# Another order of the calls of two attention layers on TensorE, ScalarE and VectorE

### What is the reference?

```python
DIM, DEPTH, HEADS, DIM_HEAD, WINDOW = 128, 2, 8, 64, 64
def _layer(x, wqkv, qs, ksc, wo, lg, lb, w1, b1, w2, b2):
    h = shift_token(x)
    q, k, v = jnp.split(h @ wqkv, 3, axis=-1)           # then to heads
    q = l2norm(q) * qs
    k = l2norm(k) * ksc
    q, k = rotary_xpos(q, k)
    o = local_attention(q, k, v)                        # window of 64, looks one window back
    x = x + o @ wo
    h = shift_token(x)
    h = (h - h.mean(-1)) / jnp.sqrt(h.var(-1) + 1e-05) * lg + lb
    a, g = jnp.split(h @ w1 + b1, 2, axis=-1)
    return x + (a * jax.nn.gelu(g, approximate=False)) @ w2 + b2
```

### Which lines change?

The calls of the two layers are put in another order on PE, ScalarE and VectorE. In the first layer v is projected ahead of q and k of the third tile, `turn` of the second and third tile come one after the other and their scores follow in a row, the three `mix` move together, and `project_h` and `project_x` of all tiles stand ahead of the hidden products. On VectorE the second tile is rotated before the first is normalised, and the second layer's first rotation comes before the last two `finish`. The second layer is ordered in a similar way, with its third tile's scores after the first tile's `turn_p`. Fillers move; there are seven in each layer, as before. Two things go with it: `project_x` waits for its own copy of the output, and `scale_last` has a semaphore of its own. No operation and no operand is changed.

```diff
--- before.py
+++ after.py
@@ -1450,13 +1450,13 @@
         norm_done = sig("norm_done", NCF)
         qkT_copy, exped, pT_copy, oT_copy = (
             sig("qkT_copy", 2 * NCF), sig("exped", NCF), sig("pT_copy", NCF), sig("oT_copy", NCF))
-        log_var, r_var, scaled, gelu_done, out_copy = (sig("log_var", NCF), sig("r_var", NCF), sig("scaled", NCF),
+        log_var, r_var, scaled, gelu_done, out_copy = (sig("log_var", NCF), sig("r_var", NCF), sig("scaled", NCF - 1),
                                                        sig("gelu_done", 3 * NCF), sig("out_copy", NCF))
         shifted, rot, q_sum, norm_steps, q_norm = (sig("shifted", 2 * NCF), sig("rot", 6 * NCF), sig("q_sum", NCF),
                                                    sig("norm_steps", NCF), sig("q_norm", NCF))
         maxed, lowered, r_den, o_norm = (sig(n, NCF) for n in ("maxed", "lowered", "r_den", "o_norm"))
-        stat, var_done, normed, mid, x_done = (
-            sig("stat", NCF), sig("var_done", NCF), sig("normed", NCF), sig("mid", 3 * NCF), sig("x_done", NCF))
+        stat, scaled_last, var_done, normed, mid, x_done = (
+            sig("stat", NCF), sig("scaled_last"), sig("var_done", NCF), sig("normed", NCF), sig("mid", 3 * NCF), sig("x_done", NCF))
         rot_sum, skip_sum = sig("rot_sum", NCF), sig("skip_sum")
         x_out = ctx.enter_context(nc.semaphore("d_x_out"))
 
@@ -1577,6 +1577,7 @@
 
                     wo, = weights(layer, "wo")
                     x, cols = residual[layer], slice(c * C + 1, (c + 1) * C + 1)
+                    pe.wait_ge(oT_copy.sem, at(oT_copy, layer, c + 1))
                     if layer + 1 < LAYERS:
                         for m in range(AP2):
                             nc.tensor.matmul(x_new(c), wo[:, m, :], oT[:, m, cols], start=False, stop=False, skip_group_check=True)
@@ -1599,7 +1600,10 @@
 
                     w1, = weights(layer, "w1")
                     out, done = ((hid_a, a_mm), (hid_g, g_mm))[half]
-                    pe.wait_ge(scaled.sem, at(scaled, layer, c + 1))
+                    if c + 1 < NCF:
+                        pe.wait_ge(scaled.sem, at(scaled, layer, c + 1))
+                    else:
+                        pe.wait_ge(scaled_last.sem, at(scaled_last, layer))
                     for m in range(3):
                         mm = nc.tensor.matmul(out(c, m)[0:HM[m]], w1[:, half, m * P:m * P + HM[m]], hn[:, tile(c)], start=True, stop=True)
                     mm.then_inc(done.sem, 1)
@@ -1623,101 +1627,101 @@
 
                 run_c[0](pe)
                 project_qk(0, 0)
+                project_v(0, 1)
                 project_qk(0, 1)
-                project_qk(0, 2)
-                project_v(0, 1)
                 project_v(0, 2)
                 project_v(0, 3)
                 project_v(0, 4)
                 project_v(0, 5)
+                project_qk(0, 2)
                 turn(0, 0)
+                start_x(0)
                 score(0, 0)
-                start_x(0)
-                keep_busy(0)
                 keep_busy(0)
                 keep_busy(0)
                 keep_busy(0)
                 turn(0, 1)
-                keep_busy(0)
+                turn(0, 2)
                 score(0, 1)
-                turn(0, 2)
+                score(0, 2)
+                turn_p(0, 0)
                 keep_busy(0)
                 keep_busy(0)
-                turn_p(0, 0)
-                score(0, 2)
                 mix(0, 0)
                 turn_p(0, 1)
                 turn_o(0, 0)
-                mix(0, 1)
                 turn_p(0, 2)
                 project_h(0, 0)
+                project_x(0, 0)
+                mix(0, 1)
+                mix(0, 2)
                 turn_o(0, 1)
-                project_x(0, 0)
-                mix(0, 2)
+                keep_busy(0)
+                turn_o(0, 2)
+                project_h(0, 1)
+                project_x(0, 1)
+                project_h(0, 2)
+                project_x(0, 2)
                 turn_h(0, 0)
-                project_h(0, 1)
+                keep_busy(0)
+                turn_h(0, 1)
                 hidden(0, 0, 1)
                 hidden(0, 0, 0)
-                turn_o(0, 2)
-                turn_h(0, 1)
-                project_x(0, 1)
                 hidden(0, 1, 1)
+                turn_h(0, 2)
                 hidden(0, 1, 0)
-                project_h(0, 2)
-                project_x(0, 2)
-                turn_h(0, 2)
+                last_product(0, 0)
                 hidden(0, 2, 1)
                 hidden(0, 2, 0)
-                last_product(0, 0)
                 project_qk(1, 0)
                 last_product(0, 1)
                 last_product(0, 2)
                 project_qk(1, 1)
-                project_qk(1, 2)
                 project_v(1, 1)
                 project_v(1, 2)
+                project_qk(1, 2)
                 project_v(1, 3)
+                turn(1, 0)
                 project_v(1, 4)
                 project_v(1, 5)
-                turn(1, 0)
                 score(1, 0)
+                turn(1, 1)
                 start_x(1)
                 keep_busy(1)
                 keep_busy(1)
                 keep_busy(1)
+                score(1, 1)
                 keep_busy(1)
-                turn(1, 1)
+                turn(1, 2)
+                turn_p(1, 0)
                 keep_busy(1)
-                score(1, 1)
-                turn(1, 2)
-                keep_busy(1)
-                keep_busy(1)
-                turn_p(1, 0)
                 score(1, 2)
+                turn_p(1, 1)
                 mix(1, 0)
-                turn_p(1, 1)
+                mix(1, 1)
                 turn_o(1, 0)
-                mix(1, 1)
                 turn_p(1, 2)
+                turn_o(1, 1)
                 project_h(1, 0)
-                turn_o(1, 1)
                 project_x(1, 0)
                 mix(1, 2)
+                project_h(1, 1)
+                project_x(1, 1)
                 turn_h(1, 0)
-                project_h(1, 1)
+                turn_o(1, 2)
+                keep_busy(1)
                 hidden(1, 0, 1)
+                project_h(1, 2)
+                project_x(1, 2)
+                turn_h(1, 1)
+                keep_busy(1)
                 hidden(1, 0, 0)
-                turn_o(1, 2)
-                turn_h(1, 1)
-                project_x(1, 1)
+                turn_h(1, 2)
+                last_product(1, 0)
                 hidden(1, 1, 1)
                 hidden(1, 1, 0)
-                project_h(1, 2)
-                project_x(1, 2)
-                turn_h(1, 2)
                 hidden(1, 2, 1)
                 hidden(1, 2, 0)
-                last_product(1, 0)
                 last_product(1, 1)
                 last_product(1, 2)
 
@@ -1795,70 +1799,70 @@
                 run_c[1](act)
                 square(0, 0)
                 copy_v(0, 1)
-                root(0, 0)
                 copy_v(0, 2)
                 copy_v(0, 3)
                 copy_v(0, 4)
-                copy_qk(0, 0)
+                root(0, 0)
                 square(0, 1)
                 copy_v(0, 5)
+                copy_qk(0, 0)
                 square(0, 2)
                 root(0, 1)
                 root(0, 2)
                 copy_qk(0, 1)
+                copy_qk(0, 2)
                 exponent(0, 0)
-                copy_qk(0, 2)
+                copy_p(0, 0)
                 exponent(0, 1)
-                copy_p(0, 0)
                 exponent(0, 2)
+                copy_o(0, 0)
                 copy_p(0, 1)
-                copy_o(0, 0)
                 copy_p(0, 2)
+                copy_o(0, 1)
+                copy_o(0, 2)
                 root_h(0, 0)
-                copy_o(0, 1)
+                root_h(0, 1)
+                root_h(0, 2)
                 scale_h(0, 0)
-                root_h(0, 1)
-                copy_o(0, 2)
                 scale_h(0, 1)
-                root_h(0, 2)
                 nc.scalar.preload_act_table_set("gelu_and_others")
                 gelu(0, 0)
                 gelu(0, 1)
+                gelu(0, 2)
                 carry(0, 0)
-                gelu(0, 2)
+                square(1, 0)
                 carry(0, 1)
+                nc.scalar.preload_act_table_set("natural_log_exp_and_others")
                 carry(0, 2)
-                nc.scalar.preload_act_table_set("natural_log_exp_and_others")
-                square(1, 0)
                 copy_v(1, 1)
                 root(1, 0)
                 copy_v(1, 2)
+                square(1, 1)
                 copy_v(1, 3)
+                root(1, 1)
+                copy_qk(1, 0)
+                square(1, 2)
                 copy_v(1, 4)
-                copy_qk(1, 0)
-                square(1, 1)
                 copy_v(1, 5)
-                square(1, 2)
-                root(1, 1)
+                copy_qk(1, 1)
                 root(1, 2)
-                copy_qk(1, 1)
                 exponent(1, 0)
```

(36 more changed lines are left out.)

### Where does the old version spend its time?

How to read it: one execution, slowest core, us unless ns; L and a number is a source line. 1 busy time by engine, 2 the same in 40 slices (tenths; PEclk the granted TensorE clock), 3 DMA queues, 4 the chain that set the end, 5 groups by cost and what they waited for, 6 DMA issues and landing times. The chain is left out here.

```text
span 428.7 us, 15717 instructions; the slowest of 8 cores (423.5 to 428.7 us)
## 1 busy us (share of the span) xinstructions
PE 375.9 (88%) x6814; PEld 289.8 (68%) x6814; DVE 263.9 (62%) x542; ACT 174.6 (41%) x356; POOL 157.4 (37%) x214
## 2 busy tenths in 40 slices
PE   2769989989999899899997999999997988887896
PEld 2336868869678688696886876644744778545696
DVE  4347676886977868869687741221449732689323
ACT  3432635336354453363541331014425443463524
POOL 1415947885563563664734530000025000051000
PEclk9977999999999999999998997579999999999999
DMA  6984000000000000000000000000000000000000
GB/s 164 244 259 133 6 2 5 3 4 3 3 3 7 2 5 3 4 5 2 5 5 2 5 3 0 2 1 0 2 0 2 2 2 0 0 2 2 2 2 18
DMA packets 8120, 9.73 MB, mean 23 GB/s; under 512 B 1098, under 2 KB 6644, under 8 KB 8052
## 3 DMA queue, kind: packets, MB, share of 16 engines
q1 hardware_dynamic: 8052, 8.73, 7.4%
HBM read 8.53 MB, written 0.20 MB: 20 GB/s over the span
## 5 line engine op out<-in xcount | busy, mean ns | idle before, releaser
L477 PE MATMUL b_wk<-b_td,b_em 64*64 64x64 f32 x1280 | 46.4, 222 | 6.4 <-DVE b_em L901 5.5
L724 ACT ACTIVATE b_us<-b_xo 64x128 f32<-64x128 f32 x64 | 17.4, 272 | 80.8 <-PE b_xo L420 80.0
L477 PEld LDWEIGHTS b_wk<-b_td,b_em 64*64 64x64 f32 x1280 | 41.8, 137 | 10.4 <-DVE b_em L901 8.0
L2010 POOL TENSOR_TENSOR d_qx<-d_qx,d_qc 128x1024 f32<-128x1024 f32 x6 | 14.2, 2362 | 80.1 <-DVE d_qx L1878 79.8
L462 PE MATMUL b_lv<-b_kq,b_kr 64*64 64x64 f32 x1536 | 37.3, 228 | 3.8 <-issue 2.2
L1158 POOL TENSOR_TENSOR b_kr<-b_kr,b_tot 128x256 f32<-128x256 f32 x40 | 30.4, 761 | 26.2 <-PE b_lv L462 26.1
L728 ACT ACTIVATE b_ysb<-b_wk 128x512 f32<-128x512 f32 x40 | 23.8, 594 | 39.4 <-PE b_wk L477 39.0
L494 PE MATMUL b_wk<-b_ysb,b_tT 64*64 64x64 f32 x1024 | 38.4, 221 | 0.0
L1144 POOL TENSOR_TENSOR b_mt<-b_mt,b_em 128x192 f32<-128x192 f32 x48 | 32.5, 678 | 14.9 <-ACT b_em L737 12.5
L462 PEld LDWEIGHTS b_lv<-b_kq,b_kr 64*64 64x64 f32 x1536 | 30.7, 138 | 8.5 <-DVE b_kq L916 4.2
L494 PEld LDWEIGHTS b_wk<-b_ysb,b_tT 64*64 64x64 f32 x1024 | 34.4, 135 | 1.0 <-ACT b_ysb L728 0.8
(11 more groups left out here) (261 smaller groups left out, 872.3 us busy)
## 6 DMA issues: line engine op xcount, KB each, us to landing
w_wqkv<-in_wqkv_dram SPq DMA_DIRECT2D x2, 768.0 KB
w_ff<-in_ff_w_dram SPq DMA_DIRECT2D x3, 256.0 KB, 4.9
w_w<-in_w_dram SPq DMA_DIRECT2D x2, 341.0 KB
w_wv<-in_v_w_dram SPq DMA_DIRECT2D x1, 512.0 KB, 6.1
w_wo<-in_out_w_dram SPq DMA_DIRECT2D x1, 512.0 KB, 10.8
w_awo<-in_wo_dram SPq DMA_DIRECT2D x2, 256.0 KB
w_wqka<-in_k_w_dram SPq DMA_DIRECT2D x1, 448.0 KB, 7.1
w_wqka<-in_q_w_dram SPq DMA_DIRECT2D x1, 448.0 KB, 8.3
```

The source lines that it names most:

```text
L477: mm = nc.tensor.matmul(wk[r, h, cols(c)], em[r, e_slot(l, h), cols(c)], td[b % 2][r, h, cols(c)], start=True, stop=True)
```

### How fast was the old version?

| | before |
|---|---|
| times of three runs | 434.0, 434.5, 430.75 us (median 434.0) |
| the profiled execution's own time | 430.47 us |
| its span, slowest core (core 6) | 428.7 us |
| spans of the 8 cores | 423.5 to 428.7 us |
| granted TensorE clock, mean of the cores | 0.952 to 0.972 |
| busy share of the span | PE 88%, PEld 68%, VectorE 62%, ScalarE 41%, GpSimd 37% |

### Faster or slower?

The edit saved 3.4% of the run time.

| | before | changed |
|---|---|---|
| median time | 432.4 us (430.0 to 434.5, 4 runs) | 421.8 us (418.8 to 429.3, 4 runs) |
| ratio | | 0.966, 95% interval 0.957 to 0.975 |
| profiled execution, its own time | 430.5 us | 418.8 us |
| slowest core's span | 428.7 us | 417.0 us |

The ratio leaves out disturbed executions, the median does not. Faster was forecast, by 8.5 us or 2.0%; the change is larger.

What follows compares the result with a forecast made beforehand. No engine was held to be full; queue order set the end, with VectorE the limit in each layer's opening. 2 x (1 + 2 + 1.5) + 3 = 12 us, about 70% taken: 8.5 us, 425.5 us from 434.0, range 418.5 to 431.5.

Steps and rivals of the forecast that it cites:

- the discount: Both layers: each term is bounded by the next queue, so about 70% of 12 us is taken, 8.5 us.
- Opening, 1 us per layer: Start of each layer: rotating the second tile first fills VectorE's 0.94 us gap before the first normalisation, about 1 us.
- Scores in a row, 2 us per layer: Third tile's scores, each layer: both turns first and scores together remove VectorE's 2.17 us wait before its maximum, 2 us.
- Nearly so: Second layer: its scores were taken as nearly in a row, so the 2 us was counted there too.
- Tails, 1.5 us per layer: First normalised output, each layer: PE waited 1.32 us, and shorter times for weights around it; earlier exponents give 1.5 us.
- The seam, 3 us: Between the layers: earlier rotation of layer 1 returns 2.5 of 3.7 us; earlier normalisation before the hidden rows' last turn, 0.5 us.
- The way to end slower: Both layer ends: held-back hidden products bunch gelu, gate and finish, 7 us each, 439.5 us; chance of slower 0.05.
- premise of a full clock: The two attention layers, the last 115 us: PE was taken to run at its full granted clock there.

Runs made afterwards that it cites:

- the scores undone: The changed kernel with only the first layer's scores put back in the old order; median 422.2 us, ratio to the kernel before 0.973 (0.965 to 0.981).

### Why the change was worth more than predicted

The change has three parts: the fronts of both layers (projections to scores), their tails (mixes to last products) and the seam between the layers (the second layer's first rotation against the first layer's finishes). A part "alone" is the kernel before with only this part in the new order; a part "undone" is the changed kernel with this part put back. Fillers are products of PE whose result nothing uses, a turn is a transpose on PE. The layer span runs from the first projection of the layers to the start of the last pair of last products, on cores whose granted clock never stood at 0.81.

**The main cause.** From their first projection to the last pair of last products, the two layers take 98.8 us in place of 111.0 us on every core that runs at full clock: 12.25 us, 5.2 us in the first layer and 7.1 us in the second. That is 2.8% of 432.4 us, of the 3.4% measured, and a ratio of 0.972 lies inside the interval, 0.957 to 0.975. The instructions and their durations are the same; PE, VectorE and ScalarE wait less for one another. The waits that vanished are those before VectorE's first normalisation (0.94 us), before the first layer's third maximum (2.17 us) and before PE's first turned output (1.32 us), and those at the seam.

**The step that failed is the discount.** The prediction added the waits up to 12 us and then took only about 70%, 8.5 us, because it held that the next queue would take back part of each. The sum before the discount is what came, 12 us against 12.25 us, in part by luck: two of its terms missed in the second layer and others were larger than given, as told below. The argument for the discount was that PE was almost full in the first layer's tail. It was, as this row of the windows of the kernel before (core 6) shows:

```profile
346.00:362.00 16.00, 15.98 (x184) 15.50 (x179) 4.03 (x12) 3.98 (x10) 0.00 (x0) 1.00 0.01 2
```

But that took next to nothing back: with the first layer's scores put back in the old order the third maximum came 2.25 us later and the layers ended 2.0 us later; with the fronts alone the first layer lost 0.15 us of its 3.3 us in the old tail. A nearly full PE behind a closed wait does not swallow it. It starts earlier by the same amount, so long as its work and its other inputs move with it.

**The parts help one another.** Layer span, from 111.0 us:

| new order of | layer span | gain | gain at full clock |
|---|---|---|---|
| seam alone | 110.8 us | 0.2 us | about 1.2 us |
| tails alone (with four more fillers) | 108.5 us | 2.5 us | about 3.5 us |
| fronts alone | 107.1 us | 3.9 us | about 4.4 us |
| fronts and seam | 102.5 us | 8.5 us | 8.5 us |
| fronts and tails | 102.1 us | 8.9 us | about 9.6 us |
| all three | 98.8 us | 12.25 us | 12.25 us |

Alone the three give 6.6 us, together 12.25 us. Part of the difference is the clock: in the four runs with an "about" the granted clock fell to 0.50, the level of 1.2 GHz, for about 3.4 us on every core, in all three together on none of the six cores counted. The last column is an estimate that takes out the 0.3 to 1.1 us by which such stretches were longer than the same calls at full clock. By it the three alone give 9.1 us, and 3.1 us belong to no single part, of which the four fillers can be up to 1.8 us. So the parts do help one another, by 1 to 3 us through the queues and by some 2.5 us because the whole order keeps the clock up. The prediction looked only for losses between the parts.

**Opening, 1 us per layer: right in the first layer, wrong in kind in the second.** In the first layer the second tile's turn came 1.0 us earlier (17.4 us against 18.4 us after the first projection), as said. In the second layer a new front gave 0.75 us without the new seam. With the seam alone VectorE stood 3.40 us before the first normalisation, and the seam gave 0.2 us; fronts and seam together gave 8.5 us, 4.4 us more than the two alone and 2.9 us more by the estimate at full clock.

**Scores in a row, 2 us per layer: right in the first layer, wrong in the second.** The first layer's wait of 2.17 us went, and undoing it cost 2.0 us. In the second layer the scores are not in a row, and the wait is still there, 2.03 us where it was 2.17 us. "Nearly so" was read too kindly out of the diff.

**Tails, 1.5 us per layer: about the right total, for more than the reason given.** Undoing them in both layers cost 3.7 us. The first layer's third statistics came 3.0 us later, its next projection 2.0 us later. The prediction named only PE's waits around the first outputs. The larger share probably comes from the output projections of all tiles standing ahead of the hidden products, so that the last tile's norm is ready sooner; no run separates the two.

**The seam, 3 us: near in size, but not by the mechanism.** Undone in the changed kernel it cost 3.3 us, 2.6 us in VectorE's waits and 0.5 to 0.7 us by a fall of the clock. It was thought of as a wait that the rotation alone saves. It pays because two gaps are filled with each other's work: the rotation fills the 1.61 us in which VectorE waited for the second tile's last product, and the finishes fill the 1.15 us in which it waited for ScalarE's squares. Taken alone it was worth 0.2 us, or 1.2 us where the clock had not yet fallen.

**The way to end slower.** Holding the hidden products back was to bunch gelu, gates and finishes and cost 7 us at each layer end. The bunching is there and small: from the third tile's statistics to the next projection the first layer takes 6.5 us in place of 5.5 us, and the second layer to its last products 6.8 us in place of 5.0 us. It gives back 2.7 us of what the tails win.

**Beyond the order.** The clock accounts for some of the spread. Two cores of the changed kernel's profile ran the second layer at a granted clock of 0.81 and took 104.3 us for the layers in place of 98.8 us. Two cores of the kernel before ran part of the first layer at a lower clock and took 113.8 us in place of 111.0 us, so that the prediction's premise of a full clock held on six of the eight. A core that does not fall there saves these 2.7 us too, about as much as lies between the order's 2.8% and the measured 3.4%; how much of the difference is due to this was not measured.

### What carries over to other kernels?

A wait on the path that a reorder closes should be counted in full, unless a row behind it shows another input that stays late; "the next engine is nearly full" is no such row. When engines run fixed queues, judge the moves as a set: ask for each call moved ahead which call of another queue its result must pass, as the root behind the copy of v that held VectorE for 3.40 us, and let two waiting jobs fill each other's gaps. Before the gains of partial orders are added up, read the granted clock of each: here falls of about 3.4 us made up some 2.5 us of what looked like help between the parts. Check on every layer or tile that the diff really makes the same move there.

### What was not expected of the hardware?

**The clock of the first layer goes with the order of the scores.** Where the second tile's scores are followed by a turn and only later by the third's (the kernel before, the seam alone, the tails alone, the scores undone), 13 of 32 profiled cores had their granted clock fall there and were 1.1 to 2.8 us late at the third maximum (3 of 8 with only the scores of the changed kernel undone); where the two scores stand in a row (the changed kernel, the fronts alone, the tails undone, the seam undone), none of 32; that holds for the changed kernel and the seam undone by themselves too, which have the same fillers as each other (0 of 16). Windows of the kernel before, core 2:

```profile
322.00:324.00 2.00, 1.09 (x6) 0.61 (x4) 1.97 (x4) 0.56 (x3) 1.26 (x2) 1.00 0.00 0
324.00:326.00 2.00, 0.97 (x9) 0.98 (x10) 2.00 (x2) 0.31 (x2) 0.00 (x0) 1.00 0.00 0
326.00:328.00 2.00, 1.39 (x8) 0.45 (x10) 1.97 (x3) 1.08 (x2) 0.00 (x0) 0.57 0.00 0
328.00:330.00 2.00, 2.00 (x32) 1.19 (x28) 0.50 (x1) 1.06 (x1) 0.00 (x0) 0.57 0.00 0
330.00:332.00 2.00, 2.00 (x28) 1.75 (x21) 1.47 (x2) 0.52 (x2) 0.00 (x0) 1.00 0.00 0
```

And of the changed kernel, core 2:

```profile
322.00:324.00 2.00, 1.39 (x6) 0.89 (x6) 1.97 (x4) 0.46 (x3) 1.36 (x2) 1.00 0.03 8
324.00:326.00 2.00, 0.87 (x8) 0.85 (x8) 2.00 (x2) 0.41 (x2) 0.00 (x0) 1.00 0.00 0
326.00:328.00 2.00, 1.92 (x19) 1.19 (x20) 1.97 (x3) 1.69 (x4) 0.00 (x0) 1.00 0.00 0
```

PE is idle for about half of 322 to 326 us in both, while VectorE is full. Before, another gap follows and the clock falls from the level of 2.4 GHz to that of 1.2 GHz for about 3.4 us (0.57 as the mean of two windows of 2 us); after, two turns and then two scores follow without a gap and it stays at 1.00. That the orders and the falls go together is shown; that the second gap is the reason is argued, and a run with fillers in that gap was not made. The page "TensorE: Matmul & The Clock Gate" of the Trainium skill, section "What's actually happening", says that the gate goes by how busy PE has been recently and that the point of change varies from run to run. That 3 of 8 cores fell with the scores undone and 5 did not is in line with it.

**The clock of the second layer goes with the seam.** With the new front and the old seam (the fronts alone, the seam undone) it fell to 0.50 on 16 of 16 cores, just after PE had stood idle for about 3.4 us (3.43 and 3.36 us on the cores read) before the layer's first turn. With the new front and the new seam (the changed kernel, the tails undone, the scores undone) PE does not wait there, and it fell there on none of 24. In the old front it fell in the second layer on 8 of 8 cores with the seam alone, on 3 of 8 with the tails alone and on none of 8 in the kernel before.

**A third level.** The granted clock of 0.81 on cores 0 and 1 of the changed kernel held from 366 us through the rest of the second layer while PE was full (20.00 us of 20 from 370 us on), and two products of 512 columns that took 1.02 us on core 2 took 1.23 us on core 0. Before it PE had been busy for most of the first layer at 1.00, with gaps such as the 1.15 us at 360 to 362 us. The layers were 5.5 us longer than at full clock. The same page of the Trainium skill, section "Seeing it yourself", names a peak-current limiter with a clock of 13/16 (0.8125), "once three cores of a die run dense matmuls", and has it take the whole die. The level agrees with the trace. That the whole die falls agrees with the run with the scores undone, where all four cores 4 to 7 stood at 0.81, but not with the changed kernel, where cores 2 and 3 of the same die stayed at 1.00; so here the measurement limits it.
